# First self attention: the scale of the queries is applied to the scores, and the scaled, transposed copy of the queries goes

**Profile.** One profiled execution on the slowest core, in us unless ns is written; L12 is line 12 of the kernel. 1 busy time (PEld: TensorE's weight loads), 2 busy tenths in 40 slices (PEclk: granted clock), 3 DMA queues, 4 the chain that ended last, 5 costly groups with the idle time before them and its releaser, 6 DMA issues. The chain is left out here.

```text
span 2887.2 us, 96002 instructions
## 1 busy us (share of the span) xinstructions
PE 2554.7 (88%) x30306; PEld 2035.4 (70%) x30307; DVE 1858.0 (64%) x5306; ACT 1775.0 (61%) x6384; POOL 1403.6 (49%) x2914
## 2 busy tenths in 40 slices
PE   4999999799999999969878969999999799999995
PEld 4889899566666666658656757777777577777774
DVE  2666666466666666665333437777777478888886
ACT  2666666355555555512555638878788577777774
POOL 0333333233333333335775446767666256666664
PEclk7999999799999999979999979999999899999997
DMA  5222222211111111013332211111111101110100
GB/s 145 66 77 70 74 76 69 51 36 36 38 37 36 38 35 38 21 52 92 80 77 70 65 51 44 47 46 44 49 44 39 35 28 31 30 30 29 29 23 12
DMA packets 252209, 143.26 MB, mean 50 GB/s; under 512 B 33568, under 2 KB 246048, under 8 KB 252064
## 3 DMA queue, kind: packets, MB, share of 16 engines
q1 hardware_dynamic: 243360, 123.45, 15.5%
q0 software_dynamic: 8704, 17.97, 1.8%
HBM read 84.41 MB, written 48.51 MB: 46 GB/s over the span
## 5 line engine op out<-in xcount | busy, mean ns | idle before, releaser
L1650 ACT ACTIVATE pr<-psT 120x512 f32<-120x512 f32 (+1 forms) x512 | 277.9, 595 | 278.8 <-PE psT L1556 278.8
L1261 ACT ACTIVATE pr<-psS,small 128x128 f32<-128x128 f32 x1024 | 364.2, 381 | 124.1 <-DVE small L1332 101.2
L1695 DVE TENSOR_REDUCE small<-psS 128x4 f32<-128x992 f32 x256 | 303.4, 1185 | 91.7 <-PE psS L1560 91.5
L1546 PE MATMUL psT<-cross_Qm,cross_xf 32*120 32x512 f32 (+1 forms) x1024 | 306.8, 642 | 34.0 <-DVE cross_xoT L1743 30.4
L1261 ACT ACTIVATION_READ_ACCUMULATOR pr<-psS,small 128x1 f32 x1024 | 223.8, 219 | 0.0
L2200 POOL DMA_INDIRECT results<-experts_ob,experts_xb x144 | 138.3, 960 | 114.8 <-ACT experts_ob L2047 99.8
L1551 PE MATMUL psS<-cross_xf,cross_Qm 32*128 32x248 f32 x1024 | 192.5, 426 | 0.8 <-DVE small L1695 0.8
L1033 POOL TENSOR_SCALAR pr<-pr,small 128x120 f32<-128x120 f32 x512 | 180.4, 372 | 24.5 <-DVE small L988 24.5
L2167 DVE SCALAR_TENSOR_TENSOR experts_bgh<-experts_bth,psS 128x256 f32<-128x256 f32 x144 | 60.7, 421 | 199.0 <-ACT experts_bth L2039 199.0
L889 ACT ACTIVATE pr<-psS,small 128x120 f32<-128x120 f32 x512 | 183.4, 388 | 5.0 <-DVE small L1007 5.0
L1332 DVE TENSOR_REDUCE small<-psS 128x8 f32<-128x1024 f32 x128 | 156.7, 1225 | 45.2 <-PE psS L1226 42.2
(11 more groups left out here) (344 smaller groups left out, 7858.1 us busy)
## 6 DMA issues: line engine op xcount, KB each, us to landing
self_parts<-results SPq DMA_DIRECT2D x64, 192.0 KB, 2.4
slots<-blank SPq DMA_DIRECT2D x18, 520.0 KB, 4.3
experts_xb<-slots SPq DMA_DIRECT2D x144, 65.0 KB, 1.9
self_near<-in_x SPq DMA_DIRECT2D x128, 64.0 KB, 1.9
between<-self_xo SPq DMA_DIRECT2D x128, 64.0 KB, 1.6
cross_x<-between SPq DMA_DIRECT2D x128, 64.0 KB, 1.8
cross_res<-between SPq DMA_DIRECT2D x128, 64.0 KB, 1.8
cross_cx<-in_ctx SPq DMA_DIRECT2D x128, 60.0 KB, 1.8
```

Source lines behind the costliest of these rows:

```text
L1261: last = act.activation(pr[e.slot % 4][:, cols], K.S[e.slot % 2][:, cols], ACT.Exp, bias=nmax[e.slot % 4][:, n:n + 1], accum_out=tot[k.slo ...
L1546: pe.matmul(T[0:size, 512 * n:512 * n + 512], xf[t.slot][rows(g), every][:, places[ck]], Qm[t.slot][rows(g), :], start=True, stop=False)
L1650: act.activation(PT[k][0:sizes[ck], half], T[0:sizes[ck], half], ACT.Exp).then_inc(exped, 1)
L1695: dve.tensor_reduce(out, src, AX.X, ALU.max, negate=True).then_inc(maxed, 1)
```

**Old kernel.**

| | before |
|---|---|
| time, median of 3 | 2889.92 us (2889.29 to 2890.79) |
| the profiled execution's own time | 2889.01 us |
| its span, first to last instruction | 2887.2 us |
| busy in the span: TensorE (PE) | 88% |
| VectorE (DVE) | 64% |
| ScalarE (ACT) | 61% |
| GpSimd (POOL) | 49% |

**Task.**

```python
xq = _rms_norm(x @ wq, q_norm_w, EPS)          # x * rsqrt(mean(x*x) + eps) * w
xk = _rms_norm(x @ wk, k_norm_w, EPS)
xv = x @ wv
...
bias = slopes[:, None, None] * rel.astype(jnp.float32)
invalid = (rel > 0) | (rel < -WINDOW)
bias = jnp.where(invalid[None, :, :], NEG, bias)
scale = 1.0 / math.sqrt(HEAD_DIM)
scores = jnp.einsum('bhqd,bhkd->bhqk', q, k) * scale + bias[None]
probs = jax.nn.softmax(scores, axis=-1)
y = jnp.einsum('bhqk,bhkd->bhqd', probs, v)
...
return y @ wo
```

**Patch.** M is applied to the turned, unscaled x (`xT`), so the scores come out without the queries' factor; VectorE multiplies them by it, per partition, in the instruction that adds the bias. The queries' scaled copy, its transpose and its half of the copy to `sT` are gone. The factor is kept in a ring of four instead of two, some waits move to other semaphores, and TensorE has one more wait, ahead of the scores.

```diff
--- before.py
+++ after.py
@@ -367,6 +367,7 @@
     BEFORE = KEYS - 32
     M, N = K.Mself, K.Nself
     last_gain = P ** -0.5
+    spread = (1.0 / (WH * P * last_gain ** 2), 1.0 / (WH * P))
     scores = [K.S[0][:, 0:512], K.S[0][:, 512:1024]]
     xM_bank = [K.S[1][:, 0:512], K.S[1][:, 512:1024]]
     turns, inputs = K.W[0], K.W[1]
@@ -384,12 +385,12 @@
         near = [sb(f"near{i}", [P, GROUPS, P]) for i in range(ring)]
         res = [sb(f"res{i}", [P, P]) for i in range(ring)]
         xT = [sb(f"xT{i}", [P, P]) for i in range(ring)]
-        xs = [sb(f"xs{i}", [P, 2 * P]) for i in range(2)]
-
-        sT = [sb(f"sT{i}", [P, 2 * (P + BEFORE)]) for i in range(ring)]
+        xs = [sb(f"xs{i}", [P, P]) for i in range(2)]
+
+        sT = [sb(f"sT{i}", [P, BEFORE + P]) for i in range(ring)]
         junk = sb("junk", [P, P])
         ss = [sb(f"ss{i}", [P, 2]) for i in range(2)]
-        rms = [sb(f"rms{i}", [P, 2]) for i in range(2)]
+        rms = [sb(f"rms{i}", [P, 2]) for i in range(ring)]
         xM = [sb(f"xM{i}", [P, WH * P]) for i in range(2)]
         pr = K.pr
         nmax = [sb(f"nmax{i}", [P, WH]) for i in range(2)]
@@ -430,7 +431,7 @@
                 def step(c):
                     a, l, s, o = c + 5, c + 1, c - 1, c - 6
                     if a.live:
-                        need(sp, scaled, (a - 4).done(2))
+                        need(sp, scaled, (a - 4).done())
                         sp.dma_start(x[a.slot][:], x_dram[a.n]).then_inc(x_in[a.slot], 16)
                     if s.live:
                         need(sp, summed, (s - 4).done())
@@ -470,13 +471,13 @@
                             last = pe.transpose(turns[:, n * P:(n + 1) * P], pr[t.slot][:, n * P:(n + 1) * P], K.ident[:])
                         last.then_inc(pT_ps, 1)
                     if m.live:
-                        need(pe, sT_sb, m.done())
+                        need(pe, xT_sb, m.done())
                         for half in range(2):
                             need(pe, xM_sb, (m - 1).done(2, half + 1))
                             for j in range(4):
                                 h = 4 * half + j
                                 last = pe.matmul(xM_bank[half][:, j * P:(j + 1) * P], M[:, h * P:(h + 1) * P],
-                                                 sT[m.slot][:, 0:P], start=True, stop=True)
+                                                 xT[m.slot][:], start=True, stop=True)
                             last.then_inc(xM_ps, 1)
                     if g.live:
                         need(pe, xT_sb, g.done())
@@ -487,12 +488,13 @@
                         pe.matmul(turns[:, 0:2 * P], xT[g.slot][:], K.Gram[:], start=True, stop=True).then_inc(gram_ps, 1)
                     if b.live:
                         need(pe, xM_sb, b.done(2))
+                        need(pe, sT_sb, b.done())
                         need(pe, biased, (b - 2).done())
                         for h in range(WH):
                             for i in range(GROUPS):
                                 last = pe.matmul(head(scores[b.slot % 2], h)[group(i), :],
                                                  xM[b.slot % 2][:, h * P + 32 * i:h * P + 32 * i + 32],
-                                                 sT[b.slot][:, P + 32 * i:P + 32 * i + KEYS],
+                                                 sT[b.slot][:, 32 * i:32 * i + KEYS],
                                                  start=True, stop=True)
                                 if h == WH - 1:
                                     last.then_inc(S_ps, 1)
@@ -510,9 +512,8 @@
                                              N[:, h * P:(h + 1) * P], start=(h == 0), stop=(h == WH - 1))
                         last.then_inc(out_ps, 1)
                     if g.live:
-                        need(pe, scaled, g.done(2))
-                        pe.transpose(inputs[:, P:2 * P], xs[g.slot % 2][:, 0:P], K.ident[:])
-                        pe.transpose(inputs[:, 2 * P:3 * P], xs[g.slot % 2][:, P:2 * P], K.ident[:]).then_inc(sT_ps, 1)
+                        need(pe, scaled, g.done())
+                        pe.transpose(inputs[:, P:2 * P], xs[g.slot % 2][:], K.ident[:]).then_inc(sT_ps, 1)
                     if a.live:
                         need(pe, x_in[a.slot], a.landed())
                         pe.transpose(inputs[:, 0:P], x[a.slot][:], K.ident[:]).then_inc(xT_ps, 1)
@@ -570,7 +571,7 @@
             @block.vector
             def _(dve):
                 for i in range(ring):
-                    dve.memset(sT[i][:, P:P + BEFORE], 0.0).then_inc(cleared, 1)
+                    dve.memset(sT[i][:, 0:BEFORE], 0.0).then_inc(cleared, 1)
                     dve.memset(pr[i][:, 0:WH * PLACE].rearrange("p (h k) -> p h k", k=PLACE)[:, :, KEYS:], 0.0).then_inc(cleared, 1)
                     for at in (0, PLACE):
                         dve.memset(near[i][at:at + BEFORE, 0, :], 0.0).then_inc(cleared, 1)
@@ -600,19 +601,19 @@
                         for k in range(2):
                             need(dve, squared, g.done(2, 1) if k else (g - 1).done(2))
                             dve.tensor_tensor_reduce(out=junk[:], in0=turns[:, k * P:(k + 1) * P], in1=x[g.slot][:],
-                                                     scale=1.0 / (WH * P), scalar=RMS_EPS, op0=ALU.mult, op1=ALU.add,
+                                                     scale=spread[k], scalar=WH * P * spread[k] * RMS_EPS, op0=ALU.mult, op1=ALU.add,
                                                      accum_out=ss[g.slot % 2][:, k:k + 1]).then_inc(squared, 1)
                     if b.live:
                         need(dve, S_ps, b.done(GROUPS))
                         need(dve, pT_ps, (b - 4).done())
-                        dve.tensor_tensor(heads(pr[b.slot]), heads(scores[b.slot % 2]),
-                                          K.alibi[:].rearrange("p (h k) -> p h k", k=KEYS), ALU.add).then_inc(biased, 1)
+                        need(dve, rooted, b.done())
+                        dve.scalar_tensor_tensor(out=heads(pr[b.slot]), in0=heads(scores[b.slot % 2]), scalar=rms[b.slot][:, 0:1],
+                                                 in1=K.alibi[:].rearrange("p (h k) -> p h k", k=KEYS), op0=ALU.mult,
+                                                 op1=ALU.add).then_inc(biased, 1)
                     if g.live:
                         need(dve, rooted, g.done())
                         need(dve, sT_ps, (g - 2).done())
-                        dve.tensor_scalar(xs[g.slot % 2][:, 0:P], x[g.slot][:], rms[g.slot % 2][:, 0:1], last_gain,
-                                          ALU.mult, ALU.mult).then_inc(scaled, 1)
-                        dve.tensor_scalar(xs[g.slot % 2][:, P:2 * P], x[g.slot][:], rms[g.slot % 2][:, 1:2], None,
+                        dve.tensor_scalar(xs[g.slot % 2][:], x[g.slot][:], rms[g.slot][:, 1:2], None,
                                           ALU.mult).then_inc(scaled, 1)
                     if b.live:
                         need(dve, biased, b.done())
@@ -627,10 +628,9 @@
                         need(dve, out_ps, o.done())
                     if g.live:
                         need(dve, S_ps, (g - 4).done(GROUPS))
-                        dve.tensor_copy(sT[g.slot][:].rearrange("p (a n) -> p a n", a=2)[:, :, 0:P],
-                                        inputs[:, P:3 * P].rearrange("p (a n) -> p a n", a=2)).then_inc(sT_sb, 1)
+                        dve.tensor_copy(sT[g.slot][:, BEFORE:], inputs[:, P:2 * P]).then_inc(sT_sb, 1)
                     if a.live:
-                        need(dve, gram_ps, (a - 4).done())
+                        need(dve, xM_ps, (a - 4).done(2))
                         dve.tensor_copy(xT[a.slot][:], inputs[:, 0:P]).then_inc(xT_sb, 1)
                     if o.live:
                         need(dve, res_in[o.slot], o.landed())
@@ -664,8 +664,8 @@
                         weigh(w, 1)
                     if g.live:
                         need(pool, squared, g.done(2))
-                        need(pool, scaled, (g - 2).done(2))
-                        pool.tensor_tensor(rms[g.slot % 2][:], ss[g.slot % 2][:], K.half[:], ALU.pow).then_inc(rooted, 1)
+                        need(pool, biased, (g - 4).done())
+                        pool.tensor_tensor(rms[g.slot][:], ss[g.slot % 2][:], K.half[:], ALU.pow).then_inc(rooted, 1)
                 pipeline(pool, step, ring, nseq, *span)
         K.passed()
 
```

**Predicted.** TensorE was taken to bound the steady part of the first self attention. The sum was 2889.9 - 7.0 (transposes) + 1.0 (added wait) - 0.3 (filling) = 2883.6 us, with 8 chances in 10 for 2880.5 to 2887.8.

**Outcome.** New time over old: 0.9952, so close to no change.

| | before | after |
|---|---|---|
| time, median of 6 | 2890.36 us (2887.15 to 2892.61) | 2876.25 us (2873.43 to 2881.16) |
| the profiled execution's own time | 2889.01 us | 2874.12 us |
| its span | 2887.2 us | 2872.3 us |

The ratio is 0.9952, with a 95% interval of 0.9942 to 0.9963: the kernel is 0.5% faster, 14.1 us by the medians and 14.9 us between the two traces.

The account below looks back on a forecast made before the run.

Parts of the forecast that it names:

- TensorE bounds the steady part: Steady part of the first self attention: TensorE busy for 69.99 of 70 us at granted clock 1.00, so it sets the time.
- a transpose costs the distance between two starts: TensorE, steady part: one 128x128 transpose less per sequence gives back 0.11 us, not 0.27; 64 sequences give 7.0 us.
- The filling brings perhaps half a microsecond: While the pipeline fills: VectorE's saved scaling and half copy bring perhaps half a microsecond, entered as 0.3 us less.
- Full clock throughout: First self attention: the 7.0 us for 64 transposes was counted at full clock, with granted clock 1.00 read in the steady part.
- One wait more ahead of the scores: TensorE, before the scores: the added wait finds its keys already copied and costs 0.01 to 0.02 us, 1 us in all.
- the way to the slower side: Before the scores: if two waits cause the 0.33 us idle, a third adds 0.16 us per sequence; 2893 us; slower: 0.04.
- The bias instruction takes as long with the scale in it: VectorE's bias instruction, now also multiplying, again takes some 557 ns for 384 elements, by about 1.06 ns per element.
- Nothing in later stages moves: Stages after the first self attention: no change in time, since their work is the same.

**Why the prediction was wrong.**

The kernel went from 2890.4 to 2876.3 us, and two things made it faster, both in the first self attention. One transpose per sequence less on a full TensorE gave 6.4 us. A shorter filling of the pipeline, from the first transpose of x to the first product with Nself (the last work of a sequence on TensorE), gave 8.65 us, mainly because the product with M no longer waits for the copy of the scaled, transposed x. That wait put back alone into the kernel after lengthened the filling by 4.6 us, and the dependence taken alone out of the kernel before shortened it by 6.0 us; in each of the two, 1.6 us are one step of the filling that did or did not run at the lower clock.

- **TensorE bounds the steady part, and a transpose costs the distance between two starts, 0.11 us, not its duration of 0.27 us; 64 of them are 7.0 us.** Right. The step went from 7.03 to 6.92 us, and with one idle transpose put back it is 7.03 again, the stretch from the first to the last product with Nself 429.98 us against 423.60. It is 6.4 us rather than 7.0, as the first sequences are transposed in the filling, while TensorE is not full. The Trainium skill, in "TensorE: Matmul & The Clock Gate", section "Part 4: PE-mode transpose", gives about 275 ns for a bf16 transpose of this size in a kernel; the trace agrees with the duration, 273 ns for float32, and shows that two of them start 0.11 us apart.
- **The filling brings perhaps half a microsecond (0.3 us in the sum).** This is the step that failed: it measured 8.65 us, of which 5.4 are a shorter ring of dependences and 3.2 the clock. The steady stretch was read and what holds there, that VectorE's savings and the waits for it are idle time off the path, was carried over to the filling. But there a step was 5.6 us at full clock against 7.0, TensorE idled in it for 0.52 us until the copy to sT and for 1.29 us until the scaling, and what was taken out of that ring came back: 1.07 us a step at full clock, 0.68 of it by M starting 0.11 instead of 0.79 us after the transpose of x. That the product with M now reads xT stood in the diff, and it was looked at only for its number of waits.
- **Full clock throughout.** The sum was made at full clock, and the page before showed the clock at 0.7 in the first slice. In the kernel before, TensorE's idle time in the filling was followed by two falls of the granted clock from 1.00 to 0.50, at 60 and 67 us, which cost 3.2 us; after the change it stayed at 1.00 from 57 us on. With idle transposes in the gaps of both kernels, 6.4 of the 8.65 us remained, and 4.8 without the one step that still ran at the lower clock, so the clock is the smaller part. Whether the change itself kept the clock up is not shown: with the idle transpose put back TensorE sat idle for the same 1.92 us before 57 us, and there the clock fell at 58 us.
- **One wait more ahead of the scores, 1 us in all; or, as the way to the slower side, 0.16 us a sequence.** Neither. The weight load behind it sat idle for 0.33 us with two waits and with three, and the step shrank by the whole 0.11 us. The 0.33 us are not the price of counted waits.
- **The bias instruction takes as long with the scale in it, 557 ns.** Too low: 618 ns. The 1.06 ns per element behind it was the difference between two operations, 557 ns for 384 elements and 421 for 256, so it could only give 557 again. The 61 ns cost nothing in the steady part, where VectorE has 27 of 70 us idle, and at most 0.03 us in a filling step: it took 5.65 us against 5.62 before when all the work and waits that the change took out were put back and this instruction kept its scale. GpSimd's root, 0.69 us, runs beside it there.
- **Nothing in later stages moves.** Nothing was seen to move: 2367.8 us behind the last product with Nself before, 2367.6 us after. The closeness is luck, for that stretch took 2362 to 2372 us in the traces of the other kernels.

The Trainium skill says in "Perfetto Trace Analysis", section "Optimization Strategy", that a kernel can have regimes with different most-contended engines, and that one should look at the gaps of the engine within the regime of interest. Here they are the steady part, where TensorE is busy for 69.98 of 70 us, and the filling, where no engine is full (TensorE 3.45 and ScalarE 3.73 us of a step of 4.55). The same change was worth 0.11 us a step in one and 1.07 us in the other.

**What to carry to other kernels.**

Cost a change twice: by what it takes from the full engine in the steady step, and by what it takes out of the ring of dependences in the filling, where every link counts that nothing else runs beside, however idle its engine is on average. A step of the filling, laid out on the timeline with its idle times and their releasers, shows which operand a matmul waits for; letting it read an earlier tile was worth 0.7 to 0.8 us a step here, with no work saved. In a kernel with many short stages look at how the clock stands in each filling as well.

**What was not expected of the hardware.**

- The bias instruction read one operand from PSUM, one from SBUF and a scalar per partition in 618 ns for 384 elements, against 557 ns without the scalar. From the 421 ns for 256 elements of the same operation with a constant scalar elsewhere, 557 ns had been estimated. Whether the scalar read from a tile is what costs the 61 ns was not measured by itself.
- The granted clock fell within the filling of the kernel before after 3 us in which TensorE had been busy for 0.97 us, and with idle transposes in the gaps it still fell once, at 57 us. In the latter kernel it had risen at 50.7 us, before the first product with M at 51.27, when TensorE had run only transposes and the product with Gram since 43 us.
- The idle transposes in the gaps of the filling made both kernels faster: 2890.35 to 2886.08 us, and, by medians that were not taken together, 2876.25 to 2869.06 us. In the first 4.1 us of it lie in the filling, in the second only 1.9 (34.61 to 32.73), and most of the rest behind the stage, unexplained.
